# Another order of the fill: statistics behind a norm, query spreads behind a transpose's copy, 11 dummies less

### Which function is being tuned?

```python
x = x + L0_xattn(layernorm(x), ctx, ctx, mask, ...)   # 16 heads, bf16 projections, causal
x = x + L0_ffn(layernorm(x), Ws1, Ws2, W1, W2, Wr)    # shared expert + 8 routed, top 2
x = x + L1_xattn(layernorm(x), ctx, bias, wq, wk, wv, wo)
x = x + L1_ffn(layernorm(x), ...)                     # 8 heads x 8 experts for values and for outputs
...
# the route of L0_ffn
logits = xf @ Wr
top_vals, top_idx = jax.lax.top_k(logits, TOP_K)
rw = jax.nn.softmax(top_vals.astype(jnp.float32), axis=-1).astype(x.dtype)
prob = jnp.trunc(jnp.einsum('tk,tke->te', rw, onehot))
```

### Which lines change?

Three lists of start() are touched. TensorE has 2 dummies instead of 13 between the second batch's queries and the transpose of the first batch's normed x1. ScalarE issues the four DMAs that spread the second batch's queries (a_spread(1)) behind the copies a_x1t(0) and a_values2(1). VectorE does the third batch's statistics (a_stats(2, 0..2)) behind the first batch's route (a_routed(0, 2)) and ahead of cut(5). No operation other than the dummies is added or taken away.

```diff
@@ TensorE, start()
                 a_values(1)
                 a_queries(1)
-                warm(13)
+                warm(2)
                 a_x1t(0)
                 warm(6)
                 a_route(0)
@@ ScalarE, start()
                 a_values(1)
                 a_queries(1)
                 cut(4)
-                a_spread(1)
                 a_x1t(0)
                 a_values2(1)
+                a_spread(1)
                 a_gap(0)
                 cut(5)
@@ VectorE, start()
                 cut(3)
-                a_stats(2, 0)
-                a_stats(2, 1)
                 a_norm2(0)
                 cut(4)
-                a_stats(2, 2)
                 a_top(0, 0)
                 a_top(0, 1)
                 a_top(0, 2)
                 a_routed(0, 0)
                 a_routed(0, 1)
                 a_routed(0, 2)
+                a_stats(2, 0)
+                a_stats(2, 1)
+                a_stats(2, 2)
                 cut(5)
                 a_second(0)
```

### What does the profiler show before the change?

The page is one execution under the profiler, slowest core; times in us unless marked ns, Lnnn a source line. Parts: engine busy times, 40 slices in busy tenths (PEclk is TensorE's granted clock), DMA queues, the critical chain, the costliest instruction groups (busy, mean ns, idle before and its releaser), DMA issues.

```text
span 1419.0 us, 34434 instructions
## 1 busy us (share of the span) xinstructions
PE 1368.7 (96%) x9536; PEld 922.6 (65%) x9692; DVE 1275.1 (90%) x5266; ACT 1223.2 (86%) x4234; POOL 928.4 (65%) x1409
## 2 busy tenths in 40 slices
PE   6678999999999999999999999999999999999997
PEld 3346666666676666667666666766666676666664
DVE  4678999999999999999999999999999999999986
ACT  4568888899988889998888999888999988889886
POOL 3124666667667666766766776676667667766777
PEclk9999999999999999999999999999999999999999
DMA  6421001000010100001010000101000011100000
GB/s 168 125 82 27 28 28 32 26 20 19 26 30 27 30 26 19 20 27 30 28 29 26 21 19 27 30 27 30 26 19 21 27 29 28 30 22 10 19 3 5
DMA packets 99967, 44.98 MB, mean 32 GB/s; under 512 B 21248, under 2 KB 99776, under 8 KB 99776
## 3 DMA queue, kind: packets, MB, share of 16 engines
q1 hardware_dynamic: 82080, 34.03, 8.6%
q10 hardware_dynamic: 17696, 8.75, 2.2%
HBM read 25.70 MB, written 8.52 MB: 24 GB/s over the span
## 4 chain that ended last, share of the span: by engine, by line
PE 88%; DVE 3%; POOL 3%; issue 2%; ACT 1%; SPq 1%; DMA 1%; ACTq 0%; POOLq 0%; DVEq 0%
PE psC L328 59%; PE psA L328 13%; PE psB L328 7%; PE psB L556 4%; PE psC L638 2%; SPq L3842 1%; PE psA L490 1%; POOL TE L3443 1%; POOL accO L3455 1%; DVE PTB L2409 1%; PE psB L577 1%; DVE TE L2542 1%; PE psA L443 1%; POOL v_sb L3448 0%; DMA k_rows<-Kc 0%
## 5 line engine op out<-in xcount | busy, mean ns | idle before, releaser
L1372 ACT ACTIVATE TE<-psC,gateO 128x128 f32<-128x128 f32 x1024 | 292.8, 375 | 45.1 <-PE psC L328 39.3
L1372 ACT ACTIVATE TE<-psC,gate 128x128 f32<-128x128 f32 x1024 | 294.1, 380 | 11.2 <-PE psC L328 6.7
L2542 DVE SCALAR_TENSOR_TENSOR TE<-psC,gateO,TE 128x128 f32<-128x128 f32 x1024 | 284.9, 343 | 16.4 <-PE psC L328 12.4
L2542 DVE SCALAR_TENSOR_TENSOR TE<-psC,gate,TE 128x128 f32<-128x128 f32 x1024 | 286.6, 342 | 11.1 <-PE psC L328 7.6
L3455 POOL TENSOR_TENSOR accO<-accO,TE 128x512 f32<-128x512 f32 x192 | 246.8, 1285 | 59.9 <-DVE TE L2542 47.7
L328 PE MATMUL psC<-Oh,ch 128*128 128x512 f32 x512 | 272.8, 533 | 0.0
L328 PE MATMUL psC<-Vh,xTh 128*128 128x512 f32 x512 | 262.7, 513 | 1.2 <-ACT PS L1372 0.9
L3443 POOL TENSOR_TENSOR TE<-TE 128x256 f32<-128x256 f32 x256 | 191.3, 747 | 43.5 <-DVE TE L2542 38.3
L328 PE MATMUL psC<-Vh,xTl 128*128 128x512 f32 x512 | 201.8, 394 | 0.0
L328 PE MATMUL psC<-Oh,cl 128*128 128x512 f32 x512 | 201.4, 393 | 0.0
L328 PE MATMUL psC<-Ol,cb 128*128 128x512 bf16 x479 | 186.6, 389 | 0.0
(11 more groups left out here) (233 smaller groups left out, 3437.9 us busy)
## 6 DMA issues: line engine op xcount, KB each, us to landing
bdB<-k_rows SPq DMA_DIRECT2D x128, 64.0 KB, 2.3
k_rows<-Kc SPq DMA_DIRECT2D x96, 64.0 KB, 2.0
Qs<-Qc SPq DMA_DIRECT2D x96, 64.0 KB, 1.9
raw<-in_L_ffn_v_w ACTq DMA_DIRECT2D x8, 512.0 KB, 4.1
raw<-in_L_ffn_o_w ACTq DMA_DIRECT2D x8, 512.0 KB, 3.7
x_sb<-in_x SPq DMA_DIRECT2D x32, 64.0 KB, 2.1
ctx_sb<-in_ctx SPq DMA_DIRECT2D x32, 64.0 KB, 2.0
bias_sb<-in_mask_Bx1xSxS_ff SPq DMA_DIRECT2D x32, 64.0 KB, 1.9
```

Source lines behind the costliest of these rows:

```text
L1372: return A.activation(o, i, func, **kw)
L2542: m = V.scalar_tensor_tensor(TE[:, i, e], psC[:, p, e * P:(e + 1) * P], gates[:, e:e + 1], TE[:, i, e], ALU.mult, ALU.add)
```

### What were the times without the change?

| | |
|---|---|
| median of 3 runs | 1420.89 us (1417.83 to 1421.06) |
| the profiled execution, its time | 1420.77 us |
| the profiled execution, its span | 1419.0 us |
| TensorE (PE) busy | 1368.7 us, 96% |
| VectorE (DVE) busy | 1275.1 us, 90% |
| ScalarE (ACT) busy | 1223.2 us, 86% |
| GpSimd (POOL) busy | 928.4 us, 65% |
| TensorE busy in 34 to 41 us | 3.18 of 7.00 us |
| TensorE busy in 41 to 50 us | 7.79 of 9.00 us |
| TensorE busy in 140 to 180 us | 39.47 of 40.00 us |

### What was predicted before the run?

With TensorE busy over nine tenths of the time from batch 7, only the fill could gain: the eighth experts' load about 4.1 us sooner, arriving whole, 1420.9 - 4.1 = 1416.8 us, range 1414.8 to 1420.3.

### What happened to the run time?

The kernel needs nearly the same time, 0.19% less.

The changed kernel took 1416.64 us (median of 17 runs, 1415.82 to 1418.62), the kernel before on the same chip 1419.11 us (17 runs). The ratio is 0.9981, with a 95% interval of 0.9974 to 0.9988: 2.5 us less, clear of zero, and within 0.3%. Two of before's 17 runs, at 3208 and 3651 us, are left out of the ratio; the other 15 lie between 1417.19 and 1421.06 us, with a median of 1419.02. The profiled execution after took 1416.10 us with a span of 1414.4 us, that of before 1420.77 us with 1419.0 us; the two spans differ by 4.6 us, nearly twice as much as the medians.

The account below looks back on a forecast made before the run.

Parts of the forecast that it names:

- The step that put the norm 4.5 us sooner: First batch's norm on VectorE in the fill: with the third batch's statistics behind it, at about 35.8 instead of 40.27 us.
- ScalarE must then not be in the way: ScalarE in the fill: four spread issues, 2.86 us, move behind the copy of transposed x1, running about 37.2 to 40.1.
- forecast 40.1: Start of the gap's exponential on ScalarE, behind the spread issues: about 40.1 instead of 44.54 us, 4.4 us sooner.
- The six dummies should bring the clock back before the products: TensorE, idle from 34.3 to 36.1 us: a short clock fall, ended by six dummies behind the transpose before the expert products.
- the start, 44.54 us: Start of the gap's exponential in the kernel before, from which the prediction counted its 4.4 us.
- The shift should arrive whole at the end: Everything behind the load of the eighth experts is released by its own predecessors, so 4.1 us reach the kernel's end.
- The statistics' own cost: VectorE: third batch's statistics, waiting for nothing now, take about 0.9 us ahead of the split of the sixth experts.

### Why was the prediction right in its time and too large in its gain?

The prediction was 1416.8 us, 4.1 us less than 1420.9. Measured were 1416.64 us and a gain of 2.5 us (ratio 0.9981, 0.9974 to 0.9988). That the time came out is luck: the prediction started from the median of three runs of the kernel before, 1420.9 us, and over 17 runs that kernel took 1419.1. A second measurement of the same change gave a ratio of 0.9993 (0.9984 to 1.0002).

**The main cause of the gain is VectorE's order.** VectorE had stood still for 5.64 us for the third batch's context while the first batch's norm was ready to go; with the third batch's statistics moved behind the norm and the route, the norm starts at 35.58 instead of 40.27 us. That part alone, with ScalarE's order and all 13 dummies as before, gave a ratio of 0.9985 (0.9976 to 0.9994). The change without that part gave 0.9993 (0.9983 to 1.0003), and VectorE waited 5.13 us again. The change with that part, but with the query spreads at their old place, gave 0.9974 (0.9963 to 0.9985); on the same chip its 11 runs (1415.90 to 1417.88 us) all lie below the 12 of the kernel without VectorE's part (1418.73 to 1420.93). The step that put the norm 4.5 us sooner held (4.7 measured).

**"ScalarE must then not be in the way" failed.** The prediction held that the 2.86 us in which ScalarE issues the four query spreads had to be moved behind the copy of the transposed x1. With the spreads left ahead of it the copy came at 37.66 instead of 36.49 us, and the gap's exponential still at 39.57 instead of 39.87; that kernel's ratio was 0.9974 (0.9963 to 0.9985). TensorE was at its six dummies until 38.5 us, at half clock, so the copy had slack; at full clock, with 13 dummies, TensorE waited 0.25 us for it. Behind the copy the same issues stand ahead of the exponential, which in the kernel with both orders and 13 dummies started 1.0 us behind its operand. So the exponential came near the forecast (39.87 us, forecast 40.1) by another path: the prediction let the spreads' issue hold it, but they were through at 39.41, and the operand came at 39.84, late because the six dummies ran at half clock.

**"The six dummies should bring the clock back before the products" failed.** In the changed kernel the clock fell to 0.50 (1.2 GHz) at about 34.9 us and stayed there to 41.8; the products took 2.05 us instead of 1.10. In all four executions with 2 full-length dummies, and in the one with 11 small ones added, the products began at half clock. The missing dummies are not always what brings the clock down: in three of the ten executions it had fallen at 33.1 to 33.4 us, ahead of the dummies, and one of these had 13. But that one, behind the longer run of work, was back at full at 36.7 us, and the two with 2 dummies only at 39.9 and 40.2. With VectorE's order alone and 13 dummies, in an execution without that fall, the sum of batch 0 came at 43.50 instead of 44.95 us, 1.4 us sooner. In the time this does not show: with VectorE's new order and the spreads at their old place the ratio is 0.9974 with 2 dummies and 0.9985 with 13, their intervals overlapping, and both orders with 13 dummies gave 0.9990 (0.9979 to 1.0001).

**The term that was mis-sized is the start, 44.54 us.** The prediction took the first profiled execution as the kernel's habit. In that one the products ran at half clock; in two further executions of the same kernel they ran at full clock and the gap's exponential came at 42.74 and 42.69 us, 1.8 us sooner. Between these and the changed kernel the lead at the sum of batch 0 is 46.78 - 44.95 = 1.8 us, and not 4.26. The Trainium skill, TensorE: Matmul & The Clock Gate, Part 1, says that the hardware watches activity on a count of its own which does not restart with a kernel. The traces fit this: one kernel met 0.50 behind an idle stretch of 3.82 us in one execution, and 1.00 throughout behind 3.44 and 3.76 us in two others.

**"The shift should arrive whole at the end" failed at batch 2.** 1.28 us of the lead went between batches 1 and 2. With 11 dummies less a packet of instructions falls right behind the issue of the fourth batch's mask row, instead of more than 3 us ahead of it. GpSimd got that row 2.9 to 3.4 us behind its issue instead of 1.8 to 2.2, SyncE's queue waited for it, and TensorE waited 2.8 to 3.1 us for the second batch's scores instead of 1.1 to 1.7. That held for four executions against five; between the sums of batches 1 and 2 the four took 29.2 to 29.9 us and the five 27.3 to 28.2. With the 11 dummies put back as matmuls of 8 columns the packet fell 3 us ahead again, and the 2.07 us, a wait of 1.47 us and 27.65 us between the sums were all back.

**The statistics' own cost** was put at 0.9 us and measured 0.6: VectorE's part of the split of the sixth experts starts 1.21 us behind the start of the scaling by the route (PTA) instead of 0.61. The prediction's own terms don't add up here either: 4.4 us less 0.9 are 3.5, and it wrote 4.1. The load of the eighth experts came 3.65 us sooner: 4.67 us at the exponential, less 0.6 for the statistics, less 0.4 for the matmuls between the exponential and the scaling, which ran longer at half clock than in the kernel before.

Read at the sum of the last batch, the changed kernel (1308.49 us) is 4.0 us ahead of the execution of before with half clock in the products (1312.47), and 0.5 and 0.8 us ahead of the two with full clock (1308.98 and 1309.25). The measured 2.5 us lie between. The changed kernel's second execution, with the 2.0 us lost behind batch 2, was at 1310.76 us, behind both of the latter: one execution of each kernel can't tell a gain of this size. How often each kernel meets half clock at this place is open: the mean granted clock of 64 executions says that those nearly free of half clock are the smaller part, but not where it lay. The two ratios of the same change, 0.9981 and 0.9993, show that the gain is known to about a microsecond or two only.

### What carries over to other kernels?

An in-order engine that waits for data of a later batch ahead of ready work of an earlier one is worth looking for in a fill: moving three small operations behind it is all of the gain that could be shown here. Before a stretch's durations go into a sum, see at which clock they were taken; where the clock was at half behind an idle stretch, another execution may well have it at full, and the row is then no base for a difference of a few microseconds. Removing dummies changed two things here besides the array's time: how long the clock stayed at half, and which transfer a packet of the instruction stream fell on.

### What did the runs show of the hardware that was not expected?

A single packet of instructions, 0.02 MB, holds one DMA engine for about 1 us (10.9% to 14.2% of 16 engines over 0.5 us, in ten executions). Where it fell 0.3 to 0.8 us behind the issue of an 8 KB mask row, that row was taken 0.7 to 1.6 us later than in executions where the packet had come 3.3 to 4.1 us ahead. Which of the two happens followed from 11 matmuls that had been taken out some 40 us earlier.

A later packet points the same way. In nine of the ten profiled executions one packet of instructions falls while SyncE issues three query transfers that start between 112.7 and 117.9 us, and these issues took 2.3 to 3.1 us. In the tenth, the first of the changed kernel, the packet came at about 119 us, behind them, and they took 1.87 us. The longest, 3.13 us, is in the changed kernel's second execution, with the packet at about 116.0 and 2.0 us lost between two batches, most of the change's gain. So this packet's place differs between two executions of one kernel, and the 1.87 us are the exception.
